# A two-layer graph attention kernel: other landing places and first loads, a later norm, and a residual added by POOL

## The chip, the cores and the metric

The kernel runs on one core of a Trainium2 chip. A core has five engines: TensorE (PE, its weight loads listed as PEld), VectorE (DVE), ScalarE (ACT), GpSimd (POOL) and SyncE (SP), which here only issues DMAs and waits. The metric is the device time of one execution in microseconds (us); lower is better.

## The reference

`x` is 4096 x 128, `adj` is a 4096 x 4096 int32 adjacency matrix of zeros and ones. Two attention layers follow one another, each with a residual and a layer norm.

```
h = x @ W_fc + b_fc
scores[i,j] = h[i].w_att[:128] + h[j].w_att[128:] + b_att       (where adj > 0, else -1e9)
x1 = layernorm(x + softmax(scores) @ h)

h1 = x1 @ W
e[i,j] = leaky_relu(h1[i].a[:128] + h1[j].a[128:], 0.01)        (where adj > 0, else -1e12)
out = layernorm(x1 + elu(softmax(e) @ h1))
```

## The kernel before

Rows are cut into 32 tiles of 128, four tiles to a group, eight groups. A group's columns are cut into four quarters of 1024, so the adjacency matrix comes in 32 steps (`STEPS`) of four pieces; a piece is 128 rows x 1024 int32, 512 KB, 4 KB for each partition.

**First layer (about the first 190 us).** SP issues the loads in the order of a list that `pieces()` makes. For every piece it picks a landing place: one of four tiles of `adj_sb` (4 KB for each partition in one run), a whole row tile of `store` that is not yet needed (tiles 24 to 31, also one run of 4 KB), or, while the last two groups are being filled, one quarter across the four tiles of such a group (`s >= 12`, four runs of 1 KB for each partition). SP waits on `converted` until the place has been read. DVE turns a piece into bytes (`convert`, L712), PE turns the bytes over (`turn_masks`, L1090), ACT writes them into `store` as the mask (`store_masks`, L470; the mask stays there for the second layer), ACT and DVE widen them (L479, L782) and PE adds up features with them (`aggregate`, L1103). After each group come `rows_back` on PE (L1118), sums and statistics on DVE (L791 to L820), a root on POOL (L381, L383) and `norm1` on ACT (L491).

**Second layer.** For each tile j of source rows, ACT makes features (L518) and, out of `grow_a`, the weights' excess in two parts (L523), DVE multiplies the mask in (L857), and PE multiplies (L1145): five of its eight groups in the first pass, three in the second (L1158). ACT and DVE work through a ring of two buffers, so ACT may start a part of tile j when PE has used that part of tile j-2. The order on each engine is written out by hand: the last two groups' `norm1`, the last group's sums, the exponentials of the last eight tiles (`exps(1)`), `hold`, `find_bad`, `shift_features` and `grow_out` stand between named tiles of the first pass. DVE runs its first 2 x `PLAIN` tiles written out, the rest in a loop.

**The end.** Groups 5, 6 and 7 end in halves of two tiles. `late_project` (PE L1192), `late_invert` (DVE L883, L884), `late_elu_parts` (ACT: exponential of two tiles into `y`, L556, then the positive part, L559), `late_finish` on DVE (L904 combines both, L906 adds the residual `x_sb`, L909 and L912 make the statistics), `late_roots` on POOL (L416, L419), `late_shifts` (DVE L918), the norm on ACT (L567) or, for the last tile, on DVE (L924), then the store.

Of the kernel before, what the change touches and what calls it, by code (L numbers as in the profile page):

```python
# [18 lines left out]
D = 128  # L19
# [34 lines left out]
EARLY = 6  # L54
PLAIN = 5
WARM = 6
FIRST = 3


SLOTS = 20  # L60


def slot_units(s):


    if s < 4:
        return {(s, c) for c in range(QUARTERS)}
    if s < 12:
        return {(TILES + s - 4, c) for c in range(QUARTERS)}
    g, c = divmod(s - 12, QUARTERS)  # L70
    return {(TILES + GROUP * g + t, c) for t in range(GROUP)}


def slot_open(s, k):


    if s < 4:
        return True
    if s < 12:
        return k // QUARTERS < GROUPS - 2 + (s - 4) // GROUP  # L80
    g, c = divmod(s - 12, QUARTERS)
    first = QUARTERS * (GROUPS - 2 + g)
    return first <= k <= first + c and k < STEPS - 1


def pieces():


    out, last = [], {}
    for k in range(STEPS):  # L90
        for t in range(GROUP):
            held = {s: max(last.get(u, -1) for u in slot_units(s)) for s in range(SLOTS) if slot_open(s, k)}
            s = min(held, key=lambda s: (held[s], s))
            for u in slot_units(s):
                last[u] = len(out)
            out.append((k, t, s, held[s] + 1))
    return out


def fast_path(nc, ident, flag, x, adj, out, w_fc, b_fc, w_att, b_att, w_gat, a_gat):  # L100
    x_rows, adj_rows, out_rows = views(x, adj, out)
    with ExitStack() as ctx:
# [87 lines left out]
        def landing(i):  # L190
            s = plan[i][2]
            if s < 4:
                return adj_sb[:, s, :]
            if s < 12:
                return store[:, TILES - 8 + s - 4, :].bitcast(I32)
            g, c = divmod(s - 12, QUARTERS)
            first = TILES - 8 + GROUP * g
            return store[:, first:first + GROUP, c * QW:(c + 1) * QW].bitcast(I32)

        def shaped(i, ap):  # L200

            return ap if plan[i][2] < 12 else ap.rearrange("p (a j) -> p a j", a=GROUP)

# [14 lines left out]
        def h_prep(p):  # L218
# [5 lines left out]
        w_landed, a_landed, bias_landed = sem("w_landed"), sem("a_landed"), sem("bias_landed")  # L224
        adj_landed = [sem(f"adj_landed{s}") for s in range(SLOTS)]
        ident_ready, ident16_ready, consts_ready, pool_step, warm_ready = (sem(n) for n in (
# [20 lines left out]
            "chain", "var_ready", "var_step", "rstd_ready", "shift_ready", "out_act", "out_dve", "out_done"))  # L247
        late_parts, late_var, late_root, late_rstd, late_shift, normed_act, normed_dve = (
            sem(n) for n in ("late_parts", "late_var", "late_root", "late_rstd", "late_shift", "normed_act", "normed_dve"))

# [49 lines left out]
        def slots(g):  # L300
            return banks[:, 2 * slot(g):2 * slot(g) + 2, :].rearrange("p a (b c) -> p (a b) c", b=2)
# [24 lines left out]
        def _(sp):  # L326
            sp.dma_start(w0, w_fc).then_inc(w_landed, 16)
            sp.dma_start(w1[:, 0:D], w_gat).then_inc(w_landed, 16)

            def load_x(g):  # L330
# [33 lines left out]
        def _(pool):  # L364
# [35 lines left out]
            def root(g):  # L400
# [10 lines left out]
                                        ).then_inc(shift_ready, 1)  # L411

            def late_roots(g, h):
                n = 2 * (g - NB) + h + 1
                pool.wait_ge(late_var, n)
                nc.gpsimd.tensor_tensor(var[:, pair(g, h)], mv[:, pair(g, h), 1], eps[:, 0:2], ALU.add  # L416
                                        ).then_inc(late_root, 1)
                pool.wait_ge(late_root, n)
                nc.gpsimd.tensor_tensor(rstd[:, pair(g, h)], var[:, pair(g, h)], minus_half[:, 0:2], ALU.pow  # L419
                                        ).then_inc(late_rstd, 1)  # L420
# [7 lines left out]
            for g in range(NB, GROUPS):  # L428
                for h in range(2):
                    late_roots(g, h)  # L430

# [5 lines left out]
        @block.scalar  # L437
        def _(act):
            act.dma_start(a_rows[0:2, :], w_att.rearrange("(s d) -> s d", s=2)).then_inc(a_landed, 16)
            act.dma_start(a_rows[2:4, :], a_gat.rearrange("(s d) o -> s (d o)", s=2)).then_inc(a_landed, 16)  # L440
# [112 lines left out]
            def late_elu_parts(g, h):  # L553
                act.wait_ge(linv_ready, NB + late_count(g, h))
                for n in (2 * h, 2 * h + 1):
                    last = nc.scalar.activation(y[:, GROUP * g + n, :], slots(g)[:, n, 0:D], ACT.Exp,  # L556
                                                scale=linv[:, GROUP * g + n:GROUP * g + n + 1])
                for n in (2 * h, 2 * h + 1):
                    last = nc.scalar.activation(positive(g)[:, n, :], slots(g)[:, n, 0:D], ACT.Relu,  # L559
                                                scale=linv[:, GROUP * g + n:GROUP * g + n + 1])  # L560
                last.then_inc(late_parts, 1)
# [89 lines left out]
            for j in range(2, 2 * PLAIN):  # L651
                first_share(j, j % 2)
                if j == 2:
                    norm1(GROUPS - 2)
                if j == 5:
                    norm1(GROUPS - 1)
                if j == 7:
                    exps(1)
                if j == 8:
                    for g in range(NB, GROUPS):  # L660
                        grow_out(g)
            act.wait_ge(nlow_ready, 2)
            act.wait_ge(low_ready, 2)
            act.wait_ge(fac_ready, 2)
            for j in range(2 * PLAIN, TILES):
                first_share(j, j % 2)
            second_share(0)
            second_share(1)
# [30 lines left out]
        def _(dve):  # L699
# [201 lines left out]
            def late_finish(g, h):  # L901
                yh = y[:, pair(g, h), :]
                dve.wait_ge(late_parts, 2 * (g - NB) + h + 1)
                chained(nc.vector.scalar_tensor_tensor(out=yh, in0=yh, scalar=1.0,  # L904
                                                       in1=positive(g)[:, 2 * h:2 * h + 2, :], op0=ALU.min, op1=ALU.add))
                chained(nc.vector.tensor_tensor(yh, yh, x_sb[:, pair(g, h), :], ALU.add))  # L906
                two = range(GROUP * g + 2 * h, GROUP * g + 2 * h + 2)
# [96 lines left out]
            for j in range(2, 2 * PLAIN):  # L1004
# [55 lines left out]
        def _(pe):  # L1060
# [500 lines left out]
```

## Time and profile before

| | us |
|---|---|
| median of 3 runs | 432.0 (431.87 to 432.43) |
| the profiled execution, its own time | 433.12 |
| its span from the first to the last instruction | 431.3 |
| PE busy | 410.6 (95%) |
| DVE busy | 337.6 (78%) |
| ACT busy | 342.2 (79%) |
| POOL busy | 61.6 (14%) |

The span is what the profile's views show. The execution's own time is 1.8 us longer than its span, and 1.1 us longer than the median of the runs. Differences between two stretches of the span can be carried over to the time as they are.

### The profile page before, as it was taken

Reading aid. Unit: us, or ns where it says so; the run is one execution under the profiler, and the core shown is the slowest. Engines: PE = TensorE matmul, PEld = TensorE weight load, DVE = VectorE, ACT = ScalarE, POOL = GpSimd, SP = SyncE. Lnnn points to the kernel's source line nnn. Section 1 sums busy time; section 2 is a strip of 40 time slices with the busy share of each in tenths; the row PEclk is TensorE's granted clock in tenths of the full one; section 3 lists DMA queues with packets and bytes.
Section 4 is the critical chain, followed back from the end, with each engine's and each line's share of the span. In section 5 each row is a group of like instructions: output and inputs, shape, how many; then the busy total and the mean of one; then the engine's idle time right before and its main releaser. Section 6 shows DMA issues by size and latency. Waiting matters only on the chain.

```text
span 431.3 us, 5526 instructions
## 1 busy us (share of the span) xinstructions
PE 410.6 (95%) x1817; PEld 254.5 (59%) x1817; DVE 337.6 (78%) x619; ACT 342.2 (79%) x436; POOL 61.6 (14%) x85
## 2 busy tenths in 40 slices
PE   7899999999999898999989999999999999999991
PEld 5787888788878686864444444444444444444440
DVE  2898898989889797887695767676767999899264
ACT  2788889889898878798697777878787998999165
POOL 1000020303021101040300000000000006545232
PEclk9999999999999999999999999999999999999997
DMA  7999999999999999400000000000000000000011
GB/s 264 396 406 410 408 408 408 410 407 409 408 410 398 393 366 386 165 2 0 0 0 1 2 0 0 0 0 2 0 0 2 0 0 2 26 24 24 24 49 53
DMA packets 26941, 71.82 MB, mean 167 GB/s; under 512 B 2329, under 2 KB 11807, under 8 KB 26911
## 3 DMA queue, kind: packets, MB, share of 16 engines
q1 hardware_dynamic: 26896, 71.44, 43.1%
q8 instruction: 16, 0.26, 0.3%
q14 instruction: 15, 0.11, 0.1%
q10 hardware_dynamic: 14, 0.00, 0.0%
HBM read 69.34 MB, written 2.10 MB: 166 GB/s over the span
## 4 chain that ended last, share of the span: by engine, by line
PE 77%; DMA 9%; DVE 6%; ACT 4%; issue 2%; POOL 1%; SPq 0%; POOLq 0%; DVEq 0%; ACTq 0%
PE banks L1145 27%; PE banks L1103 20%; PE banks L1158 19%; DMA store<-in_adj 6%; PE banks L1090 5%; DMA adj_sb<-in_adj 2%; DVE mask L712 2%; DVE ring L857 2%; PE banks L1118 1%; PE banks L1075 1%; PE banks L1179 1%; DMA x_sb<-in_x 1%; ACT x_sb L491 1%; ACT ring L523 1%; PE banks L1136 1%
## 5 line engine op out<-in xcount | busy, mean ns | idle before, releaser
L1145 PE MATMUL banks<-ring,feats_all 128*128 128x512 f32 x300 | 129.3, 592 | 1.2 <-DVE ring L857 1.2
L1103 PE MATMUL banks<-ring,feat 128*128 128x512 f32 x512 | 125.9, 397 | 0.5 <-ACT ring L479 0.4
L857 DVE SCALAR_TENSOR_TENSOR ring<-ring,store 128x1536 f32<-128x1536 f32 x65 | 94.4, 1492 | 40.5 <-ACT ring L523 40.2
L523 ACT ACTIVATE ring<-grow_a,minus,fac 128x1536 f32<-128x1536 f32 x64 | 92.8, 1453 | 23.7 <-PE banks L1145 22.2
L1103 PEld LDWEIGHTS banks<-ring,feat 128*128 128x128 f32 x512 | 93.5, 188 | 19.5 <-DVE feat L773 0.5
L1145 PEld LDWEIGHTS banks<-ring,feats_all 128*128 128x128 f32 x300 | 56.8, 190 | 72.8 <-issue 64.8
L1158 PE MATMUL banks<-deep_ring,feats_all 128*128 128x512 f32 x180 | 78.7, 593 | 0.0
L470 ACT COPY store<-banks 128x2048 uint16<-128x2048 uint16 x31 | 57.8, 1866 | 21.4 <-PE banks L1090 21.4
L479 ACT CAST ring<-store 128x1024 fp32r<-128x1024 uint8 x62 | 63.3, 1049 | 1.1 <-PE banks L1103 0.4
L1158 PEld LDWEIGHTS banks<-deep_ring,feats_all 128*128 128x128 f32 x180 | 33.6, 190 | 39.3 <-issue 38.7
L857 DVE SCALAR_TENSOR_TENSOR deep_ring<-deep_ring,store 128x1536 f32<-128x1536 f32 x30 | 51.1, 1746 | 4.7 <-ACT deep_ring L523 4.7
L712 DVE TENSOR_SCALAR mask<-store 128x1024 uint8<-128x1024 int32 x78 | 51.0, 687 | 3.9 <-DMA store<-in_adj 3.3
L782 DVE CAST ring<-store 128x1024 fp32r<-128x1024 uint8 x66 | 45.1, 688 | 8.9 <-ACT store L470 7.0
L523 ACT ACTIVATE deep_ring<-grow_b,minus,fac 128x1536 f32<-128x1536 f32 x30 | 48.0, 1675 | 0.9 <-PE banks L1158 0.9
L1090 PE MATMUL banks<-ident,mask 128*128 128x128 bf16 x512 | 38.2, 221 | 5.9 <-DVE mask L712 5.8
L1090 PEld LDWEIGHTS banks<-ident,mask 128*128 128x128 bf16 x512 | 30.0, 98 | 15.6 <-DVE mask L712 8.2
L712 DVE TENSOR_SCALAR mask<-adj_sb 128x1024 uint8<-128x1024 int32 x50 | 33.1, 687 | 3.2 <-DMA adj_sb<-in_adj 3.0
L403 POOL TENSOR_TENSOR var<-mv,eps 128x4 f32<-128x4 f32 x5 | 8.1, 1621 | 162.2 <-DVE mv L898 162.2
L381 POOL TENSOR_TENSOR var<-mv,eps 128x4 f32<-128x4 f32 x8 | 5.4, 677 | 180.6 <-DVE mv L814 180.6
L491 ACT ACTIVATE x_sb<-y,shift,rstd 128x128 f32<-128x128 f32 x32 | 13.2, 484 | 2.9 <-DVE shift L820 2.9
L518 ACT ACTIVATE feats_all<-x_sb,nlow,low 128x127 f32<-128x127 f32 x30 | 14.4, 479 | 0.0
L383 POOL TENSOR_TENSOR rstd<-var,minus_half 128x4 f32<-128x4 f32 x8 | 13.1, 1635 | 0.6
(150 smaller groups left out, 293.6 us busy)
## 6 DMA issues: line engine op xcount, KB each, us to landing
store<-in_adj SPq DMA_DIRECT2D x78, 512.0 KB, 12.6
adj_sb<-in_adj SPq DMA_DIRECT2D x50, 512.0 KB, 12.5
x_sb<-in_x SPq DMA_DIRECT2D x4, 512.0 KB, 7.5
out_x<-y SPq DMA_DIRECT2D x5, 256.0 KB, 2.1
out_x<-y SPq DMA_DIRECT2D x6, 128.0 KB, 2.0
store<-in_L_gnn_W_fc SPq DMA_DIRECT2D x1, 64.0 KB, 1.9
store<-in_L_gnn_W SPq DMA_DIRECT2D x1, 64.0 KB, 1.9
store<-in_L_gnn_b_fc ACTq DMA_DIRECT2D x2, 0.5 KB
```

Source lines behind the costliest of these rows:

```text
L470: nc.scalar.copy(store[:, rows(g), c * QW:(c + 1) * QW].bitcast(U16), turned[:, k % 2].rearrange("p t q l -> p t (q l)").bitcast(U16)).the ...
L479: nc.scalar.copy(ring_slot(n), masks(k, n)).then_inc(grown_act, 1)
L491: last = nc.scalar.activation(x_sb[:, GROUP * g + n, :], y1[:, n, :], ACT.Identity, bias=shift1[:, n:n + 1], scale=rstd1[:, n:n + 1])
L518: nc.scalar.activation(to[:, 0:D - 1], x_sb[:, j, 0:D - 1], ACT.Identity, bias=nlow[:, j:j + 1], scale=low[:, j:j + 1])
L523: nc.scalar.activation(to, source, ACT.Relu, bias=minus1[:, :], scale=fac[:, j:j + 1]).then_inc(excess_ready, 1)
L712: nc.vector.tensor_scalar(shaped(i, mask8[:, i % 6, :]), landing(i), 0.0, float(MASK_BYTE), ALU.is_gt, ALU.mult).then_inc(converted, 1)
L782: nc.vector.tensor_copy(ring_slot(n), masks(k, n)).then_inc(grown_dve, 1)
L857: nc.vector.scalar_tensor_tensor(out=r, in0=r, scalar=1.0, in1=m, op0=ALU.add, op1=ALU.mult).then_inc(weights_ready, 1)
L1090: last = nc.tensor.transpose(turned[:, k % 2, t, m, :], rows_[:, m * P:(m + 1) * P], ident16[:, :])
L1103: last = nc.tensor.matmul(acc[:, g % 2, :], feat[:, 2 * q + b, part, :], ring1[:, n, b * GROUP * P:(b + 1) * GROUP * P], start=(q == 0 and ...
L1145: ins = nc.tensor.matmul(acc_of(g), feats(j), ring[u][c][:, at_:at_ + BANK], start=j == 0, stop=last)
L1158: ins = nc.tensor.matmul(acc_of(g), feats(j), late_ring(j)[:, (g - NB) * BANK:(g - NB + 1) * BANK], start=j == 0, stop=j == TILES - 1)
```

## The change

- The two weight loads `w_fc` and `w_gat` are issued by ACT, ahead of ACT's four small loads, instead of by SP ahead of the loads of `x`.
- The landing places become a table, `PLACES`. Whole row tiles of a group may be used one step of four pieces longer. A group being filled has two places of two tiles x two quarters (two runs of 2 KB for each partition), one of four tiles x quarter 1 and one of four tiles x quarter 3 (four runs of 1 KB), in place of four of four tiles x one quarter.
- In the second layer's first pass `norm1` of the last group moves from after tile 5 to after tile 7 on ACT, its `shifts1` on DVE from 5 to 6, `total` and `hold` from 6 to 8, `exps(1)` from 7 to 10, `shift_features(1)` from 7 to 11, `find_bad` from 8 to 10, `spread_sources` on PE from 6 to 10, `grow_out` of the last three groups from 8 to 13. `PLAIN` is 6 instead of 5.
- In the last three groups ACT makes the positive part first and the exponential second, POOL adds `x_sb` to the positive part in place (`late_residual`, two tiles at a time), and DVE drops its addition.

```diff
-PLAIN = 5
+PLAIN = 6
+def places():
+    rows = [(t, 1, 0, QUARTERS) for t in range(TILES - 2 * GROUP, TILES)]
+    rest = []
+    for first in (TILES - 2 * GROUP, TILES - GROUP):
+        rest += [(first, 2, 2, 2), (first + 2, 2, 2, 2), (first, GROUP, 1, 1), (first, GROUP, 3, 1)]
+    return rows + rest
+PLACES = places()
+SLOTS = 4 + len(PLACES)
 def slot_units(s):
     if s < 4:
         return {(s, c) for c in range(QUARTERS)}
-    if s < 12:
-        return {(TILES + s - 4, c) for c in range(QUARTERS)}
-    g, c = divmod(s - 12, QUARTERS)
-    return {(TILES + GROUP * g + t, c) for t in range(GROUP)}
+    first, tiles, quarter, quarters = PLACES[s - 4]
+    return {(TILES + t, c) for t in range(first, first + tiles) for c in range(quarter, quarter + quarters)}
-def slot_open(s, k):
+def slot_open(s, k, t):
     if s < 4:
         return True
-    if s < 12:
-        return k // QUARTERS < GROUPS - 2 + (s - 4) // GROUP
-    g, c = divmod(s - 12, QUARTERS)
-    first = QUARTERS * (GROUPS - 2 + g)
-    return first <= k <= first + c and k < STEPS - 1
+    first, _, quarter, quarters = PLACES[s - 4]
+    filled = k - QUARTERS * (first // GROUP)
+    if quarters == QUARTERS:
+        return filled <= 0
+    if quarter == 3:
+        return filled == 3 and (k < STEPS - 1 or t < 2)
+    return 1 <= filled <= quarter
...
         @block.sync
-            sp.dma_start(w0, w_fc).then_inc(w_landed, 16)
-            sp.dma_start(w1[:, 0:D], w_gat).then_inc(w_landed, 16)
...
         @block.gpsimd
+            def late_residual(g, h):
+                ph = positive(g)[:, 2 * h:2 * h + 2, :]
+                pool.wait_ge(late_pos, late_count(g, h))
+                nc.gpsimd.tensor_tensor(ph, ph, x_sb[:, pair(g, h), :], ALU.add).then_inc(late_base, 1)
             for g in range(NB, GROUPS):
                 for h in range(2):
+                    late_residual(g, h)
+                for h in range(2):
                     late_roots(g, h)
...
         @block.scalar
+            act.dma_start(w0, w_fc).then_inc(w_landed, 16)
+            act.dma_start(w1[:, 0:D], w_gat).then_inc(w_landed, 16)
             act.dma_start(a_rows[0:2, :], ...)
...
             def late_elu_parts(g, h):
                 act.wait_ge(linv_ready, NB + late_count(g, h))
                 for n in (2 * h, 2 * h + 1):
+                    last = nc.scalar.activation(positive(g)[:, n, :], slots(g)[:, n, 0:D], ACT.Relu, scale=...)
+                last.then_inc(late_pos, 1)
+                for n in (2 * h, 2 * h + 1):
                     last = nc.scalar.activation(y[:, GROUP * g + n, :], slots(g)[:, n, 0:D], ACT.Exp, scale=...)
-                for n in (2 * h, 2 * h + 1):
-                    last = nc.scalar.activation(positive(g)[:, n, :], slots(g)[:, n, 0:D], ACT.Relu, scale=...)
                 last.then_inc(late_parts, 1)
...
                 first_share(j, j % 2)
                 if j == 2:
                     norm1(GROUPS - 2)
-                if j == 5:
+                if j == 7:
                     norm1(GROUPS - 1)
-                if j == 7:
+                if j == 10:
                     exps(1)
-                if j == 8:
-                    for g in range(NB, GROUPS):
-                        grow_out(g)
             act.wait_ge(nlow_ready, 2)
...
             for j in range(2 * PLAIN, TILES):
                 first_share(j, j % 2)
+                if j == 13:
+                    for g in range(NB, GROUPS):
+                        grow_out(g)
...
             def late_finish(g, h):
                 yh = y[:, pair(g, h), :]
-                dve.wait_ge(late_parts, 2 * (g - NB) + h + 1)
+                dve.wait_ge(late_base, late_count(g, h))
+                dve.wait_ge(late_parts, late_count(g, h))
                 chained(nc.vector.scalar_tensor_tensor(out=yh, in0=yh, scalar=1.0,
                                                        in1=positive(g)[:, 2 * h:2 * h + 2, :], op0=ALU.min, op1=ALU.add))
-                chained(nc.vector.tensor_tensor(yh, yh, x_sb[:, pair(g, h), :], ALU.add))
...
-                if j == 5:
+                if j == 6:
                     shifts1(GROUPS - 1)
-                if j == 6:
+                if j == 8:
                     total(GROUPS - 1)
                     hold(1)
-                if j == 7:
+                if j == 10:
+                    find_bad()
+                if j == 11:
                     shift_features(1)
-                if j == 8:
-                    find_bad()
...
                 first_share(j, j % 2)
-                if j == 6:
+                if j == 10:
                     for g in range(NB, GROUPS):
                         spread_sources(g)
```

## Rows read from the trace of the kernel before

**Rows 1.** The page: busy shares, then the span in 40 slices of 10.8 us.

```profile
PE 410.6 (95%) x1817; PEld 254.5 (59%) x1817; DVE 337.6 (78%) x619; ACT 342.2 (79%) x436; POOL 61.6 (14%) x85
...
DMA  7999999999999999400000000000000000000011
GB/s 264 396 406 410 408 408 408 410 407 409 408 410 398 393 366 386 165 2 0 0 0 1 2 0 0 0 0 2 0 0 2 0 0 2 26 24 24 24 49 53
```

**Rows 2.** Chain that ended last, first layer: start us, us, what.

```profile
96.83 3.72 PE banks L1103 x16
...
116.92 3.71 PE banks L1103 x16
...
132.08 1.02 PE banks L1103 x5
133.10 13.09 DMA store<-in_adj
...
159.18 10.05 DMA adj_sb<-in_adj
...
170.40 3.72 PE banks L1103 x16
```

**Rows 3.** Windows: length, busy us (count) of PE, PEld, DVE, ACT, POOL; clock, DMA share, GB/s.

```profile
130.00:132.00 2.00, 2.00 (x27) 1.95 (x26) 1.97 (x6) 1.31 (x2) 0.00 (x0) 1.00 1.04 410
156.00:158.00 2.00, 2.00 (x15) 1.50 (x14) 2.00 (x4) 1.97 (x3) 0.00 (x0) 1.00 1.10 349
132.00:170.00 38.00, 34.17 (x230) 27.23 (x229) 32.24 (x77) 30.04 (x31) 6.40 (x10) 1.00 1.05 383
```

**Rows 4.** Timeline of the first 7 us: start us, us, instruction, idle time before it.

```profile
0.75 0.39 SPq L327 DMA_DIRECT2D store<-in_L_gnn_W_fc  x1
...
1.67 0.99 SPq L331 DMA_DIRECT2D x_sb<-in_x  x2
...
5.73 1.12 PE L1067 MATMUL banks<-ident,x_sb 128*128 128x128 f32 x4 [1.16 <-DMA x_sb<-in_x]
...
6.89 0.59 ACT L452 COPY store<-banks 128x512 f32<-128x512 f32 x1 [2.83 <-PE banks L1067]
```

**Rows 5.** Timeline around tiles 3 to 6 of the second layer's first pass.

```profile
199.82 17.33 PE L1145 MATMUL banks<-ring,feats_all 128*128 128x512 f32 x40
...
204.80 2.89 DVE L857 SCALAR_TENSOR_TENSOR ring<-ring,store 128x1536 f32<-128x1536 f32 x2
...
208.97 1.62 POOL L381 TENSOR_TENSOR var<-mv,eps 128x4 f32<-128x4 f32 x1 [18.85 <-DVE mv L814]
210.67 1.86 POOL L383 TENSOR_TENSOR rstd<-var,minus_half 128x4 f32<-128x4 f32 x1
...
212.76 1.65 ACT L491 ACTIVATE x_sb<-y,shift,rstd 128x128 f32<-128x128 f32 x4 [2.92 <-DVE shift L820]
...
218.38 4.53 PE L1145 MATMUL banks<-ring,feats_all 128*128 128x512 f32 x10 [1.23 <-DVE ring L857]
...
231.13 2.96 ACT L523 ACTIVATE ring<-grow_a,minus,fac 128x1536 f32<-128x1536 f32 x2 [0.87 <-PE banks L1145]
```

**Rows 6.** Chain that ended last, the end of the last group.

```profile
422.15 0.63 ACT y L556 x2
422.78 0.53 ACT ring L559 x2
423.32 0.44 DVE y L904
423.79 0.44 DVE y L906
...
425.36 0.44 DVE y L906
...
426.67 0.20 POOL var L416
```

**Rows 7.** POOL's groups by line and form: busy us, mean ns, idle time before.

```profile
L407 POOL TENSOR_TENSOR rstd<-var,minus_half 128x4 f32<-128x4 f32 x5 | 6.4, 1285 | 0.4
...
L416 POOL TENSOR_TENSOR var<-mv,eps 128x2 f32<-128x2 f32 x6 | 1.4, 226 | 18.6 <-DVE mv L912 18.6
L370 POOL CAST ident<-ident 128x128 bf16<-128x128 f32 x1 | 0.3, 291 | 0.1
L372 POOL MEMSET eps<- 128x4 f32 x1 | 0.1, 102 | 0.0
```

More of the change, by code:

```diff
@@ L54 @@
 EARLY = 6
-PLAIN = 5
+PLAIN = 6
 WARM = 6
 FIRST = 3
-SLOTS = 20
+def places():
[6 more added lines that the diff above has]
+SLOTS = 4 + len(PLACES)
 def slot_units(s):
@@ L91, in pieces @@
         for t in range(GROUP):
-            held = {s: max(last.get(u, -1) for u in slot_units(s)) for s in range(SLOTS) if slot_open(s, k)}
+            held = {s: max(last.get(u, -1) for u in slot_units(s)) for s in range(SLOTS) if slot_open(s, k, t)}
             s = min(held, key=lambda s: (held[s], s))
@@ L193, in landing @@
                 return adj_sb[:, s, :]
[L194 to L198, printed above, removed]
+            first, tiles, quarter, quarters = PLACES[s - 4]
+            if tiles == 1:
+                return store[:, first, :].bitcast(I32)
+            return store[:, first:first + tiles, quarter * QW:(quarter + quarters) * QW].bitcast(I32)
         def shaped(i, ap):
-            return ap if plan[i][2] < 12 else ap.rearrange("p (a j) -> p a j", a=GROUP)
+            s = plan[i][2]
+            tiles = 1 if s < 4 else PLACES[s - 4][1]
+            return ap if tiles == 1 else ap.rearrange("p (a j) -> p a j", a=tiles)
         turned = banks[:, 0:4, :].rearrange("p b c -> p (b c)").bitcast(BF16).rearrange(
@@ L224, in fast_path @@
         w_landed, a_landed, bias_landed = sem("w_landed"), sem("a_landed"), sem("bias_landed")
-        adj_landed = [sem(f"adj_landed{s}") for s in range(SLOTS)]
+        adj_landed = {s: sem(f"adj_landed{s}") for s in sorted({p[2] for p in plan})}
         ident_ready, ident16_ready, consts_ready, pool_step, warm_ready = (sem(n) for n in (
@@ L247, in fast_path @@
             "chain", "var_ready", "var_step", "rstd_ready", "shift_ready", "out_act", "out_dve", "out_done"))
-        late_parts, late_var, late_root, late_rstd, late_shift, normed_act, normed_dve = (
-            sem(n) for n in ("late_parts", "late_var", "late_root", "late_rstd", "late_shift", "normed_act", "normed_dve"))
+        late_parts, late_pos, late_base, late_var, late_root, late_rstd, late_shift, normed_act, normed_dve = (
+            sem(n) for n in ("late_parts", "late_pos", "late_base", "late_var", "late_root", "late_rstd", "late_shift",
+                             "normed_act", "normed_dve"))
         def rows(g):
@@ L555, in late_elu_parts @@
                 for n in (2 * h, 2 * h + 1):
+                    last = nc.scalar.activation(positive(g)[:, n, :], slots(g)[:, n, 0:D], ACT.Relu,
+                                                scale=linv[:, GROUP * g + n:GROUP * g + n + 1])
+                last.then_inc(late_pos, 1)
+                for n in (2 * h, 2 * h + 1):
                     last = nc.scalar.activation(y[:, GROUP * g + n, :], slots(g)[:, n, 0:D], ACT.Exp,
-                                                scale=linv[:, GROUP * g + n:GROUP * g + n + 1])
-                for n in (2 * h, 2 * h + 1):
-                    last = nc.scalar.activation(positive(g)[:, n, :], slots(g)[:, n, 0:D], ACT.Relu,
                                                 scale=linv[:, GROUP * g + n:GROUP * g + n + 1])
```

## The prediction

> **What bounds the kernel now.** I read the page first. PE is busy for 95% of the span, and the DMAs run at their full rate for the first 16 of 40 slices and then stop [rows 1]. So there is a loading stretch up to about 175 us, where either the loads or the engines can be last, then two passes of pure work, and an end in which every engine has gaps.
>
> The chain that ended last separates these. Up to 132 us it runs through PE: one step of the first layer to the same place four steps on takes 116.92 - 96.83 = 20.09 us, that is 5.02 us a step [rows 2]. A step loads 2.10 MB, which takes 5.1 us at 410 GB/s [rows 3], so the engines are a little faster than the loads and eat up the head start. From 133.10 to 169.23 us the chain is three waits for pieces of `adj`; PE takes 170.40 - 132.08 = 38.32 us for seven steps, where its own pace asks for 7 x 5.02 = 35.2 us [rows 2]. That 3.1 us is what earlier landings can give at most. Behind 170.40 us the chain is work again, so a stage that ends earlier moves all that follows by the same time.
>
> In that same stretch the rate falls from 410 to 349 GB/s while the DMA engines are no less busy (share 1.04 and 1.10) [rows 3]: the queue is not empty, the bytes move less well. The list in the code says why: from piece 100 on, ten pieces land as four runs of 1 KB for each partition instead of one of 4 KB.
>
> In the second layer's first pass the timeline shows PE without a gap over tiles 2 to 5, 4.29 us a tile by its 40 rows, and one stall of 1.23 us before tile 6 [rows 5]. The chain's last pieces are ACT, DVE and POOL with PE done [rows 6].
>
> **The weight loads on ACT's queue.** Two issues leave SP, so the loads of `x` and every piece behind them are issued 1.67 - 0.75 = 0.92 us earlier [rows 4]. The weights' 128 KB still have to move, now at the same time as `x`: 0.32 us at 410 GB/s [rows 3]. Net 0.60 us; bounds 0 (the shared start takes all of it) and 0.92 us (the weights move in the gap before the first bytes of `x`). ACT's five small loads, and its first work behind them, go back by two issues, at most 0.92 us. ACT's first copy starts at 6.89 us after 2.83 us of idle time [rows 4], which covers that. PE wants the small loads before it turns `x` over, and it waited for `x` until 5.73 us [rows 4]; if they now land last, the engines start no earlier. That costs the end of the stage nothing, since the loads end it and the engines have the faster pace.
>
> **The landing places.** Going through the list by hand: of the ten pieces with 1 KB runs (100 to 102, 111 to 115, 120, 121) two keep such a place, four (112 to 115) get whole row tiles, and four (100, 101, 120, 121) get two runs of 2 KB. A piece takes 1.28 us at 410 GB/s and 1.50 us at 349 [rows 3], so each cost 0.22 us extra: 2.2 us. The 38 us at 383 GB/s say 38 x (1 - 383/410) = 2.5 us [rows 3], which agrees. The trace has no piece of 2 KB runs; it is bounded by 0 and 0.22 us, and as it makes a third of the additional runs I take 0.07 us. After: 2 x 0.22 + 4 x 0.07 = 0.72 us, a saving of 1.5 us; bounds 0.9 (2 KB as bad as 1 KB) and 1.8 us (as good as 4 KB). That some pieces may be issued earlier I cost at nothing: the DMA engines had work all the time (share 1.05 over 38 us) [rows 3].
>
> Both together bring the last landings 2.1 us forward, less than the 3.1 us that PE can follow. I take 2.1 us, bounds 0.9 and 2.7.
>
> **The order in the second layer.** PE's stall before tile 6 goes back through DVE to ACT: ACT waited 2.92 us for the shift of group 7 and then spent 1.65 us on its norm [rows 5], all ahead of tile 6's excess. The shift was late because POOL's two instructions took 1.62 and 1.86 us from 208.97 us on [rows 5]. Put two tiles later, the wait is gone: the root is ready at 212.53 us, and ACT comes to the norm about 218 us. The norm's 1.65 us remain. Tile 4's first mask is done at 204.80 + 2.89/2 = 206.3 us and PE takes that tile at 199.82 + 2 x 4.29 = 208.4 us, 2.1 us later [rows 5]; that lead hides 1.65 us, and ACT gets back 0.87 us with each tile [rows 5]. One new wait: after tile 11 ACT wants `shift_features(1)`, which now stands behind tile 11's masks on DVE. ACT stands for about a mask and a half, 1.5 us, less the 0.87 us that it idles anyway: 0.6 us late, inside the lead. `grow_out` after tile 13 (three copies, about as much as the norm) is covered in the same way, and `find_bad`, `total` and `hold` lie in DVE's idle time; if the lead were gone, each would cost its excess over 0.87 us. So 1.23 us, bounds 0 (the stall comes back elsewhere) and 1.23.
>
> **The end.** On the chain DVE's addition stands twice, 423.79 and 425.36 us, and the next instruction starts 0.46 us after it [rows 6]: 0.92 us go. POOL's addition comes in. It starts when the positive part is done, which is now first, so beside it runs the exponential of 0.53 us that DVE waits for anyway. Its duration is not in the trace. POOL takes 0.10 us for a tiny instruction and 0.29 us for one input of 128 elements, so 1.5 ns an element [rows 7]: 256 elements with one input 0.48 us, with two at worst twice the slope, 0.87 us. I take 0.65 us. The first half's addition then ends about 0.2 us after the exponential, with the hand-over; the second half's runs while DVE makes the first half's statistics. So 0.92 - 0.2 = 0.7 us, bounds 0.9 (0.48 us) and 0.4 us (0.87 us). POOL's root of the first half, now queued behind the second addition, is needed later than that.
>
> A rule speaks against this part. POOL's adds of four numbers took 1.62 us beside DVE's masking and 0.23 us (two numbers) at the end of the kernel, where DVE does less [rows 5, 7]; two-input work of DVE seems to hold POOL up. The Trainium skill, "SBUF — State Buffer", section "Who interferes with whom", says that a DVE instruction with two SBUF inputs and a GpSimd instruction that reads SBUF exclude each other, the second one waiting for all of the first. The rows agree. By that rule the second addition could wait for DVE's combining instruction of 0.44 us [rows 6]; it has about that much room before DVE wants it, so the sum would be 0.3 to 0.7 us instead of 0.7. "GPSIMD Engine Reference", section "Performance versus the Vector engine", gives about 2.6 cycles at 1.2 GHz for each element of such an addition, an estimate of 0.56 us for 256, inside the bounds.
>
> **Sum.** 2.1 + 1.2 + 0.7 = 4.0 us: the profiled execution would go from 433.12 to 429.1. The runs' median is 1.1 us lower, so 428.0 us. Bounds added: 0.9 + 0 + 0.4 = 1.3 us and 2.7 + 1.2 + 0.9 = 4.8 us.
>
> **Rivals.**
> - *The engines hold the loading stretch.* DVE is busy 1.97 and 2.00 of 2 us there [rows 3]; if its own pace in the last steps is 5.3 us and not 5.02, seven steps take 37.1 us, and the stage gains 1.2 us or, with the steps behind, 0.8. Against it: PE stood for 3.8 of 38 us [rows 3]. 432.0 - 0.8 - 1.9 = 429.3 us.
> - *The stall moves.* ACT's wait after tile 11 or the norm after tile 7 meets a shorter lead than I read. 432.0 - 2.1 - 0.7 = 429.2 us.
> - *The loads do not gain.* The small loads come behind `x`, the 2 KB runs are as slow as those of 1 KB, and a fetch of code falls in. 432.0 - 1.9 = 430.1 us.
> - *Slower: POOL's addition is held up.* In the last group the two additions stand one behind the other on POOL, from 422.78 us on, and DVE combines the second half behind the second one. Without loss it may do so as late as 425.36 us, where its own addition of that half starts now, 2.6 us later [rows 6]. With d us for each addition the end so costs 2d - 2.6 us. POOL's power of four numbers took 1.29 us in the mean beside a busy DVE [rows 7]; an addition of that and 0.65 us, 1.9 us, would cost 1.2 us. The gains of the other parts, 3.3 us, are eaten up at d = 2.9 us, and past 3.4 us the kernel is slower by more than 0.2%, some 433 us. Against it: at the end DVE has little to do beside POOL, and POOL's adds there took 0.23 us [rows 7].
>
> **How the numbers follow.** Forecast 0.55 (428.0, its own range 427.2 to 428.8); engines hold 0.17; stall moves 0.10; loads do not gain 0.08; POOL held up 0.05; and 0.05 that landings gain the full 3.1 us, 427.0. The range 426.8 to 430.0 leaves out POOL held up and the loads that do not gain, 0.13, and some of the spread of the others. What a measurement can tell from no change is about 0.2%, 0.9 us; only POOL held up, or two mishaps together, get to 431.1. Faster 0.88, same 0.06, slower 0.06.
>
> **What would show it.** Loads: `x` issued at 0.75 us, no window from 132 to 165 us below about 370 GB/s except around two pieces, PE's idle time there down from 3.8 to below 2 us, and the place of 170.40 at 168.3. Second layer: no idle time of PE between the first tile and the last, ACT's norm of group 7 with no wait. End: POOL's additions of 0.5 to 0.9 us each, and 426.67 (POOL's last root) nearer to PE's last product by 0.7 us. I am wrong if windows at 2 KB runs stay near 350 GB/s, if DVE waits for `late_base` by more than 0.5 us, or if PE stops at tiles 8 to 14.

## The result and the profile after

| | before | after |
|---|---|---|
| median of the runs, us | 432.22 (431.79 to 432.91) | 429.36 (428.73 to 430.35, 6 runs) |
| ratio, 95% interval | | 0.9935 [0.9918, 0.9953] |
| profiled execution, own time / span | 433.12 / 431.3 | 429.6 / 427.8 |

The kernel is 2.86 us faster. The forecast was 428.0 us; the measured time lies 1.4 us above it, inside the range (426.8 to 430.0) but outside the likeliest case's own range (427.2 to 428.8).

The page of the changed kernel: busy shares, then the span in 40 slices, then two lines of the list of DMA issues (size, median us from issue to landing).

```profile
PE 411.2 (96%) x1817; PEld 255.5 (60%) x1817; DVE 333.9 (78%) x613; ACT 342.1 (80%) x436; POOL 67.2 (16%) x91
...
DMA  8999999999999999500000000000000000000012
GB/s 296 393 408 410 408 408 409 409 408 410 408 409 405 398 398 316 212 2 0 0 1 2 0 0 0 0 0 2 0 0 2 0 0 2 26 25 25 25 37 66
...
store<-in_L_gnn_W_fc ACTq DMA_DIRECT2D x1, 64.0 KB, 3.0
store<-in_L_gnn_W ACTq DMA_DIRECT2D x1, 64.0 KB, 4.3
```

Beside [rows 1], DVE has lost six instructions and POOL has gained six, as the diff says. The two weights now take 3.0 and 4.3 us to land.

Windows of the changed kernel, columns as in [rows 3].

```profile
130.00:132.00 2.00, 2.00 (x10) 1.64 (x9) 0.80 (x2) 2.00 (x2) 0.00 (x0) 1.00 1.03 410
156.00:158.00 2.00, 2.00 (x11) 1.62 (x10) 1.97 (x5) 1.97 (x3) 0.00 (x0) 1.00 1.01 402
132.00:170.00 38.00, 37.59 (x265) 30.66 (x264) 35.37 (x84) 32.47 (x34) 6.55 (x10) 1.00 1.01 378
```

The stretch that moved bytes at 349 GB/s now moves them at 402. PE's idle time from 132 to 170 us falls from 3.8 to 0.4 us. But the average over that stretch did not rise: it is 378 GB/s, against 383 before. From 162 to 170 us four windows of 2 us show 332, 319, 292 and 254 GB/s here, and 303 to 334 in a second profile of the same kernel (after_again, below), where a kernel with the new landing places alone (only_places, below) has 371 to 406. SP issues these loads later than there, piece 120 at 162.43 us instead of 161.04.

The chain that ended last, changed kernel: its beginning, the later part of the first layer, and the end (start us, us, what).

```profile
2.82 4.91 DMA b_att_sb<-in_L_gnn_b_att
...
8.04 1.05 PE banks L1087 x4
...
119.69 3.71 PE banks L1123 x16
...
139.79 3.72 PE banks L1123 x16
...
149.19 3.83 PE banks L1123 x16
...
166.33 7.82 DMA adj_sb<-in_adj
...
175.76 3.65 PE banks L1123 x16
...
189.90 6.87 PE banks L1165 x16
...
420.78 0.73 POOL ring L426
...
421.54 0.44 DVE y L925
...
425.19 0.49 ACT y L587
```

In [rows 2] the chain left PE at 133.10 us and ran through three loads, of which [rows 2] shows two. The third is this one:

```profile
146.94 11.13 DMA store<-in_adj
```

Now the chain stays on the engines up to 166 us, and only one load of `adj` is left. The chain begins with a small load that no row of before had on it.

Timeline of the changed kernel's first 9 us.

```profile
0.76 0.99 SPq L340 DMA_DIRECT2D x_sb<-in_x  x2
...
5.55 0.28 DVE L737 TENSOR_REDUCE row_mean<-store 128x1 f32<-128x128 f32 x1 [4.39 <-DMA store<-in_L_gnn_W]
...
7.78 0.27 PE L1225 MATMUL banks<-ident,store 5*128 5x5 f32 x1 [1.46 <-DMA b_att_sb<-in_L_gnn_b_att]
...
7.97 1.11 PE L1087 MATMUL banks<-ident,x_sb 128*128 128x128 f32 x4
```

`x` is issued at 0.76 us, 0.91 us earlier than in [rows 4]. But PE turns it over at 7.97 us, 2.24 us later than before, since it waits for `b_att`, whose load took 4.91 us.

PE's timeline at the start of the second layer, and the last group's end, changed kernel.

```profile
189.74 7.03 PE L1165 MATMUL banks<-ring,first_feats 128*128 128x512 f32 x16
...
199.21 38.79 PE L1165 MATMUL banks<-ring,feats_all 128*128 128x512 f32 x90
...
420.78 0.73 POOL L426 TENSOR_TENSOR ring<-ring,x_sb 128x256 f32<-128x256 f32 x1 [2.00 <-ACT ring L575]
421.10 0.64 ACT L575 ACTIVATE ring<-banks,linv 128x128 f32<-128x128 f32 x2
421.54 0.42 DVE L925 SCALAR_TENSOR_TENSOR y<-y,ring 128x256 f32<-128x256 f32 x1 [1.05 <-POOL ring L426]
421.60 0.66 ACT L579 ACTIVATE y<-banks,linv 128x128 f32<-128x128 f32 x2
421.82 0.73 POOL L426 TENSOR_TENSOR ring<-ring,x_sb 128x256 f32<-128x256 f32 x1 [0.31 <-ACT ring L575]
```

PE runs 90 matmuls without a gap where [rows 5] had the stall before tile 6. At the end DVE waits for POOL's addition until 421.54 us, some 0.3 us beyond the exponential (420.60 + 0.63 = 421.23).

**Where the time came from.** The stages are cut at four places of the trace: the start of the second layer's first product, of the second pass's first product and of its last product, and the end of the last norm.

| us | first layer | first pass | second pass | end | end of last norm |
|---|---|---|---|---|---|
| before | 190.34 | 141.01 | 88.54 | 8.47 | 428.36 |
| after | 189.74 | 139.54 | 88.54 | 7.86 | 425.68 |
| gained | 0.60 | 1.47 | 0 | 0.61 | 2.68 |
| forecast | 2.1 | 1.23 | 0 | 0.7 | 4.0 |

The order and the end came out near the forecast. The loads and landing places gave 0.6 us instead of 2.1. That is what the experiments had to explain.

### The profile page after: what moved, and what is told of

Read it like the earlier page. It is cut to its first block, busy times and chain, and to the rows that moved or that the text cites. A ratio compares the mean times of both kernels' runs of the same rounds, so it can differ in the third digit from the quotient of the medians.

```text
span 427.8 us, 5522 instructions
## 1 busy us (share of the span) xinstructions
PE 411.2 (96%) x1817; PEld 255.5 (60%) x1817; DVE 333.9 (78%) x613; ACT 342.1 (80%) x436; POOL 67.2 (16%) x91
## 4 chain that ended last, share of the span: by engine, by line
PE 86%; DVE 4%; DMA 3%; issue 2%; ACT 2%; POOL 0%; ACTq 0%; POOLq 0%; DVEq 0%
PE banks L1165 32%; PE banks L1123 22%; PE banks L1178 19%; PE banks L1110 6%; DVE mask L732 2%; DMA adj_sb<-in_adj 2%; PE banks L1095 2%; PE banks L1138 1%; DVE ring L802 1%; DMA b_att_sb<-in_L_gnn_b_att 1%; PE banks L1199 1%; PE banks L1087 1%; PE banks L1156 1%; PE banks L1212 1%; ACT ring L498 1%
## 5 line engine op out<-in xcount | busy, mean ns | idle before, releaser
L390 POOL TENSOR_TENSOR var<-mv,eps 128x4 f32<-128x4 f32 x8 | 5.4, 676 | 179.8 <-DVE mv L834 179.8
```

## The experiments

The theory after the result: the small loads now share the DMA engines with `x` and land late, the engines start late, and they then hold the first layer, so that the earlier landings can't be used. The rival: single late landings (in the profile after, one piece lands 2.82 us behind the one ahead of it, inside the 7.82 us of the chain above) took the gain, and the late start costs nothing.

This table has what all profiles of the study show, in us. "First aggregate" is when PE's first `aggregate` starts. "Lag" is how long after a piece's landing its conversion on DVE starts; "last lands" is piece 127, the last one. A kernel with neither the new loads nor the new places has the first layer of before.

| kernel | weights on | places | first aggregate | piece 95 lands, lag | piece 123 lands, lag | last lands | first layer ends |
|---|---|---|---|---|---|---|---|
| before | SP | old | 23.34 | 135.62, 0.27 | 174.51, 0.02 | 179.80 | 190.34 |
| only_order | SP | old | 23.22 | 135.27, 0.40 | 174.32, 0.02 | 179.42 | 189.91 |
| norm_alone | SP | old | 24.38 | 135.34, 1.49 | 174.19, 0.02 | 179.22 | 189.93 |
| only_loads | ACT | old | 26.39 | 135.28, 3.58 | 174.08, 0.02 | 179.11 | 189.75 |
| only_places | SP | new | 23.09 | 135.32, 0.28 | 172.68, 0.02 | 177.69 | 188.64 |
| no_loads | SP | new | 23.87 | 135.30, 1.06 | 172.68, 0.02 | 177.89 | 188.67 |
| shared_add | SP | new | 23.77 | 135.25, 0.98 | 172.64, 0.02 | 178.12 | 188.65 |
| rows_only | SP | whole rows only | 22.52 | 135.74, 0.27 | 174.55, 0.02 | 180.39 | 190.14 |
| split_loads | one on each | new | 24.61 | 135.50, 1.58 | 172.82, 0.07 | 177.85 | 188.78 |
| after | ACT | new | 26.11 | 135.34, 3.31 | 174.15, 0.02 | 179.37 | 189.74 |
| after_again | ACT | new | 26.22 | 135.37, 3.38 | 172.64, 1.17 | 179.16 | 189.41 |
| no_tail | ACT | new | 25.20 | 135.36, 2.27 | 172.65, 0.03 | 177.66 | 188.61 |
| twice_added | ACT | new | 25.50 | 135.24, 2.70 | 172.57, 0.42 | 177.95 | 188.61 |
| small_first | ACT, last | new | 29.42 | 137.33, 4.55 | 176.22, 0.71 | 182.57 | 192.50 |

In all fourteen profiles the first layer ends 15.6 to 16.0 us after DVE starts to convert piece 123 (its landing plus its lag). In eleven of them that start follows the landing by at most 0.07 us, so the landing holds the stage there; in after_again, twice_added and small_first DVE comes to the piece later, and the engines hold it. Nothing waits for the last landings: pieces 124 to 127 are converted 0.8 us or more after they land in every profile.

**The changed kernel once more (after_again).** No edit; it shows what varies between two profiles of one kernel.

> The changed kernel once more, unchanged, for a second trace and beside the others on one chip. Theory S (the small loads on ACT's queue land behind x): PE again turns x over only at about 8.0 us, and the first layer runs at the engines' pace. Rival G (a gap in the landings took the rest of the gain): the late gap of 2.8 us between two pieces near 171 us comes back in the same place, and the time is again 2.9 us below the kernel before. If the gap is chance and not of the kernel, it is absent here, the profiled first layer ends 1 to 1.5 us sooner, and the runs spread by about as much.

Measured: 429.54 us, ratio 0.9944 [0.9931, 0.9957]. The pieces that landed late in the first profile land in their turn here (piece 123 at 172.64 us, not 174.15), but DVE isn't there: the conversion of piece 123 starts 1.17 us after its landing, at 173.81 us, against 174.17 in the first profile. The first layer ends only 0.33 us sooner, where 1 to 1.5 us were expected of a gap by chance. From 120 us to the end of the first layer the chain names no load at all. Where after's chain has the load of 7.82 us, here it has (start us, us, what)

```profile
169.38 3.83 PE banks L1123 x16
173.21 0.89 PE banks L1138 x8
```

So in after the late landing cost 0.3 to 0.4 us beyond the late engines, and the rival in its strong form, that the late start costs nothing, fell. This profile has a gap of 2.79 us as well, ahead of piece 126, but DVE converts that piece only 1.93 us after it has landed.

**The weights back on SP (no_loads), or one on each queue (split_loads).**

```diff
 @block.sync
+    sp.dma_start(w0, w_fc).then_inc(w_landed, 16)
+    sp.dma_start(w1[:, 0:D], w_gat).then_inc(w_landed, 16)   # not in split_loads
 @block.scalar
-    act.dma_start(w0, w_fc).then_inc(w_landed, 16)
-    act.dma_start(w1[:, 0:D], w_gat).then_inc(w_landed, 16)  # kept in split_loads
```

> The changed kernel with the two weight loads back on SP. Theory S: PE turns x over at 5.7 us instead of 8.0, the engines are 2.3 us ahead and the loads are last again; pieces land about 1 us later than in the changed kernel but without most of the 1 KB runs, so piece 123 lands at about 173.1 us and the kernel takes 432.2 - 1.4 - 1.5 - 0.6 = 428.7 us, some 0.7 us less than the changed kernel. Rival G: the engines' start does not matter, the gap stays, and the kernel is 0 to 1 us slower than the changed one, 429.4 to 430.4 us.

> The changed kernel with one weight load on SP ahead of x and one on ACT ahead of the small loads: x is issued 0.45 us later than in the changed kernel, the small loads 0.45 us sooner. Theory S (small loads that share the engines with x come late): they still meet x; PE turns x over between 5.7 and 8.0 us, and the first layer ends between the kernel with both loads on SP (first product of the second layer at 188.67 us) and the changed one (189.4 to 189.7). If two issues less are enough, PE starts by 6.3 us, the loads end the stage and it ends at 188.2 us. Rival (the number of loads on ACT does not matter, only that x is early): PE at 8.0 us as in the changed kernel.

Measured: no_loads 429.50 us, 0.9941 [0.9926, 0.9956]; split_loads 429.32 us, 0.9933 [0.9919, 0.9946]. By its time no_loads lies in the rival's range and not at the 428.7 us of the theory, and neither kernel can be told from the changed one by it. The traces tell them from two of the four profiles with the changed loads: the first layer ends at 188.67 and 188.78 us, 0.6 to 1.1 us sooner than in after and after_again, and the last norm at 424.61 and 424.70 us instead of 425.68 and 425.35. But no_tail and twice_added, which have the loads of after, end it at 188.61 us; their first aggregate starts at 25.20 and 25.50 us, not at 26.11 and 26.22. So the late start costs something in two of these four profiles only. In no_loads the chain runs through loads again (start us, us, what):

```profile
138.25 12.40 DMA store<-in_adj
...
151.41 11.04 DMA store<-in_adj
...
188.83 6.87 PE banks L1166 x16
```

With the engines early enough, the landings hold the stage. The medians can't show such a difference well: from the end of the last norm to the end of the span, the last store took 2.15 us in after and 3.24 us in after_again, with nothing changed, and from 2.15 to 3.64 us over all profiles.

**One part of the change alone (only_loads, only_places).** Each is before with the loads' or the landing places' part of the diff, nothing else.

> The kernel before with only the two weight loads moved to ACT's queue. Theory S: PE turns x over at about 8.0 us, 2.3 us later than before; the pieces land about 1 us sooner, and as the 1 KB runs still slow the last ones, the loads end the stage: 0 to 1.0 us faster than before, 431.2 to 432.2 us. Rival (the small loads are not late by themselves): PE starts at 5.2 us or sooner and the kernel is 0.6 to 0.9 us faster.

> The kernel before with only the new landing places. Forecast of the prediction: 1.5 us less (0.9 to 1.8), 430.7 us, with piece 123 landing at about 173.0 us instead of 174.5 and windows of 2 KB runs near 390 GB/s. Rival (2 KB runs as bad as 1 KB): 0.9 us less. Rival G (a landing gap appears with the new places): 0 to 0.5 us less.

Measured: only_loads 431.87 us, 0.9990 [0.9981, 0.9999]; only_places 430.94 us, 0.9969 [0.9958, 0.998], 1.41 us below the 432.35 us of before in the same set of runs. The windows of only_places (columns as in [rows 3]):

```profile
156.00:158.00 2.00, 1.93 (x18) 1.38 (x16) 2.00 (x5) 1.48 (x2) 0.00 (x0) 1.00 1.03 408
132.00:170.00 38.00, 35.52 (x238) 28.40 (x237) 33.49 (x78) 31.36 (x34) 6.45 (x10) 1.00 1.03 397
```

The chain of only_places (start us, us, what):

```profile
138.30 12.39 DMA store<-in_adj
...
151.44 10.99 DMA store<-in_adj
...
188.80 4.31 PE banks L1156 x10
```

The places alone bring the last landing from 179.1 to 179.8 us (four profiles with the old places) to 177.69 and move the end of the stage by 1.3 to 1.7 us. The loads alone change the last landing by less than the profiles differ, although `x` is issued 0.9 us earlier: piece 28 lands at 48.29 us instead of 49.1 to 49.4, but by piece 95 the lead is gone (135.28 against 135.27 to 135.62).

**The small loads first, then the weights, all on ACT (small_first).**

```diff
-    act.dma_start(w0, w_fc).then_inc(w_landed, 16)
-    act.dma_start(w1[:, 0:D], w_gat).then_inc(w_landed, 16)
...
     act.dma_start(b_att_sb[0:1, :], b_att)...
+    act.dma_start(w0, w_fc).then_inc(w_landed, 16)
+    act.dma_start(w1[:, 0:D], w_gat).then_inc(w_landed, 16)
```

> The changed kernel with ACT's four small loads issued first and the two weight loads behind them. Theory S: what is issued later shares with x, so now the weights are late (DVE's sum over the first weight and PE's turn of it start at 6 to 7 us instead of 5.6), and PE turns x over at 7 to 8.5 us: no gain over the changed kernel. Rival (only the tiny loads suffer, being many small packets): PE starts at 5.7 to 6.3 us and the first layer ends 0.7 to 1.2 us sooner.

Measured: 433.86 us, 1.0037 [1.0023, 1.005], slower than before. Its chain begins with (start us, us, what)

```profile
2.59 8.02 DMA store<-in_L_gnn_W
...
10.74 0.45 PE banks L1222
```

A load of 64 KB took 8.02 us here, where it took 1.9 us ahead of `x` in before. The first aggregate starts 3.2 to 3.3 us later than in after_again and after, and the first layer ends 2.8 to 3.1 us later. The landings come later too (piece 95 by 2.0 us), but DVE lags 4.55 us behind them there and 0.71 us at piece 123, so they are not what holds the stage. This is the clearest evidence that the engines' start sets the end of the stage when it is late enough.

**Whole rows only (rows_only).** The no_loads kernel with `rest += []`, so that every piece lands in runs of 4 KB and there are eight fewer places.

> The changed kernel with the weight loads on SP and only whole rows as landing places, none inside a group being filled: every piece is one run of 4 KB, but from piece 116 on a piece can be issued only three conversions ahead. If run length alone is what the places bring, pieces 100 to 115 land every 1.28 us and the last ones keep that pace, the first layer ending at 188.3 us or sooner. If the number of places matters, the last twelve pieces land every 1.5 to 2 us and the first layer ends 2 to 6 us later than with the table.

A single run: 430.67 us. Its first layer ends at 190.14 us, 1.5 us later than no_loads, though no piece has short runs. That lies between the two expectations (188.3 us or sooner, or 2 to 6 us later). Its chain has two loads of 5.78 and 5.07 us from 162.95 us on: they are issued late, for want of a free place. So the number of places counts as well as the length of the runs.

**The order alone (only_order), and one norm of it alone (norm_alone).** only_order has the second layer's part of the diff; norm_alone is before with one line moved.

```diff
-                if j == 5:
-                    norm1(GROUPS - 1)
                 if j == 7:
+                    norm1(GROUPS - 1)
                     exps(1)
```

> The kernel before with only the new order of the second layer's first pass. From first to last product of that pass 139.54 us instead of 141.01, as in every kernel with the new order so far, and the first layer and the end as before: 1.5 us less. Rival (the stall went with something else of the change): 141.0 us.

> The kernel before with one move of that order alone: the last group's norm goes from after tile 5 to after tile 7 on ACT, all else stays where it was. If that one wait was the stall and nothing hangs on the norm, the pass takes 139.5 us. If the other moves were needed, DVE now waits after tile 6 for the norm's sum (total), the masks of tile 7 come about 1 us late and the pass takes 140.3 to 141 us.

A single run each: 431.31 and 431.56 us. The first pass takes 139.54 us in only_order, as in every kernel with the order, and 139.59 us in norm_alone, against 141.01 us in every kernel without it. DVE's timeline in norm_alone:

```profile
212.46 2.92 DVE L856 SCALAR_TENSOR_TENSOR ring<-ring,store 128x1536 f32<-128x1536 f32 x2 [0.15 <-ACT ring L523]
219.58 0.69 DVE L824 TENSOR_REDUCE sd<-x_sb 128x4 f32<-128x512 f32 x1 [4.20 <-ACT x_sb L491]
```

DVE stands 4.20 us for the norm, because `total` was left after tile 6; PE loses 0.05 us by it. So the norm's place is the part that pays; the other moves of the order are worth 0.05 us.

**The end (no_tail, twice_added, shared_add).** no_tail is after with the end of before. twice_added has a second, useless addition of the residual on POOL ahead of each. shared_add is no_loads with the first half's addition on DVE, ahead of its combining, and the second half's on POOL.

```diff
# twice_added, late_residual
+                nc.gpsimd.tensor_tensor(ph, ph, x_sb[:, pair(g, h), :], ALU.add).then_inc(late_first, 1)
+                pool.wait_ge(late_first, late_count(g, h))
# shared_add, late_finish
-                dve.wait_ge(late_base, late_count(g, h))
+                if h == 0:
+                    ph = positive(g)[:, 0:2, :]
+                    dve.wait_ge(late_pos, late_count(g, h))
+                    chained(nc.vector.tensor_tensor(ph, ph, x_sb[:, pair(g, h), :], ALU.add))
+                else:
+                    dve.wait_ge(late_base, g - NB + 1)
```

> The changed kernel with the end as before (exponential first, DVE adds the residual). If POOL's addition brings what the two traces say, the time from PE's last product to the last norm goes back from 7.86 to 8.47 us and the kernel is 0.6 us slower than the changed one; everything ahead of 417 us stays. Rival: the shorter end is only the other order on ACT or a different store, then it stays near 7.9 us.

> The changed kernel with POOL adding the residual twice, one addition behind the other, so that its work for a half is 1.5 us instead of 0.73 (the output holds the residual twice in the last three groups). The prediction's price 2d - 2.6 us against the kernel before gives +0.3 to +0.4 us for d of 1.5: the time from PE's last product to the last norm is 8.8 to 8.9 us, against 8.47 before and 7.86 after. Rival (POOL's work is hidden, DVE's or ACT's own pace sets the end): it stays below 8.2 us.

> The changed kernel with both weight loads on SP and the residual shared out: in each of the last three groups DVE adds it to the first half's positive part, while ACT still makes the exponential that DVE would wait for, and POOL adds it to the second half, while DVE makes the first half's statistics. If the 0.3 us for which DVE waits for POOL in the first half is what POOL's addition costs on the path, the time from PE's last product to the last norm falls from 7.86 to 7.55 us, and the kernel is 0.3 us faster than with both additions on POOL: 429.2 us, spread by the last store. Rival (DVE's addition is in the way of what follows it): 7.9 to 8.3 us.

Measured: no_tail 429.64 us, 0.9942 [0.9927, 0.9957]; twice_added (a single run) 430.92 us; shared_add 429.78 us, 0.9941 [0.9926, 0.9956]. The end takes 8.46 us in no_tail, 9.15 in twice_added, 7.77 in shared_add, against 7.86 in after. Timeline of twice_added:

```profile
421.13 0.72 POOL L428 TENSOR_TENSOR ring<-ring,x_sb 128x256 f32<-128x256 f32 x1
421.21 0.93 DVE L929 SCALAR_TENSOR_TENSOR y<-y,ring 128x256 f32<-128x256 f32 x1 [1.84 <-POOL ring L430]
```

DVE's combining started 0.08 us into an addition of POOL and took 0.93 us instead of 0.42. That adds to the two additions themselves, and the end came out 0.25 to 0.35 us above the 8.8 to 8.9 us that the prediction's formula (2d - 2.6 us) gives. Timeline of shared_add:

```profile
420.23 0.42 DVE L930 SCALAR_TENSOR_TENSOR y<-y,ring 128x256 f32<-128x256 f32 x1 [0.16 <-ACT y L579]
...
420.73 0.72 POOL L429 TENSOR_TENSOR ring<-ring,x_sb 128x256 f32<-128x256 f32 x1 [3.04 <-ACT ring L575]
...
421.49 0.43 DVE L930 SCALAR_TENSOR_TENSOR y<-y,ring 128x256 f32<-128x256 f32 x1
```

The first half is combined sooner, and then the second half waits for POOL's addition (420.73 + 0.72 = 421.45): 0.09 us gained where 0.3 was expected. No version of the study is faster than the changed kernel by more than the runs scatter.

## Why the prediction was right or wrong

**The loads: wrong, and this is the step that failed.** The text saw that the small loads might land last and said: "That costs the end of the stage nothing, since the loads end it and the engines have the faster pace." It costs nothing in two of the four profiles with the changed loads and new places, and 0.7 to 1.1 us in the other two. Over the table of the experiments, kernels with the new places and all their places kept end the first layer at 188.6 to 188.8 us while the first aggregate starts by 25.5 us, and 163.1 to 163.6 us after the first aggregate when that starts later: 26.11 gives 189.74, 26.22 gives 189.41, 29.42 gives 192.50. The engines have the faster pace, but it is not enough: DVE's lag behind the landing fell from 7.64 us at piece 28 to 3.31 at piece 95 and was still 1.07 us at piece 115. In no_tail it was 0.04 us there, and the stage ended at 188.61.

What the end of the stage hangs on is the conversion of piece 123, and that starts when the piece has landed and DVE has come to it. In only_places both are so at 172.71 us, and the stage ends 15.9 us later. In after_again the piece has landed as early, at 172.64, but DVE comes to it at 173.81, and the stage ends 0.77 us later. In after the piece lands at 174.15 us, 1.5 us out of its turn, and is converted at once. By the pace of after_again DVE would have come to it at about 173.7 us (an estimate: its first aggregate is 0.11 us earlier). So of the 1.1 us by which after ends this stage later than only_places, some 0.7 are the late start's and some 0.4 the late landing's.

**The loads' own term: mis-sized.** 0.60 us net was forecast for the landings (bounds 0 to 0.92). Nothing of it was left at piece 95, which lands at 135.24 to 135.37 us with the weights on ACT and at 135.25 to 135.62 with them on SP (without small_first and rows_only). It was lost in single intervals of 1.7 to 2.3 us between two landings, instead of 1.28: from piece 28 to piece 95 the profiles with the weights on ACT have two of them (twice_added one), those with them on SP one (norm_alone none). Others end between 142 and 149 us in 13 of the 14 profiles.

Their cause is open, but the traces have a candidate, which the prediction's third rival named, a fetch of code. Over all profiles 53 such intervals (above 1.62 us) end before 170 us. In 46 of them, or at most 1.5 us ahead, starts a DMA packet that the profile calls `instruction`, of 8 or 16 KB; a stretch as long has one in about 31 of 100 cases elsewhere. Most of these packets, 159 of 221 from 20 to 170 us, have no such interval beside them, so that they make the gaps is not shown.

**The small loads' price: too low.** They were said to go back by two issues, at most 0.92 us. The issue of `b_att` did move by 0.94 us (1.88 to 2.82); its landing then took 4.91 us in after and 5.42 in after_again, beside the traffic of `x`, and PE turned `x` over 2.24 and 2.89 us later than in before. Over all profiles that turn starts at 5.50 to 6.80 us with both weights on SP (seven) and at 7.61 to 8.62 with them on ACT ahead of the small loads (five). The rival "the engines hold the loading stretch" named the right end at 429.3 us, by a slower pace of DVE; it came about by a later start.

**The landing places: right.** 1.5 us was forecast. With the new places the last piece lands at 177.66 to 178.12 us where the engines are early enough (six profiles, mean 177.86), with the old ones at 179.11 to 179.80 (four, mean 179.39): 1.53 us; piece 123, on which the end of the stage hangs, lands 1.6 us earlier in the mean of the same profiles. The prices were near too: from landing to landing, single gaps apart, a piece with 2 KB runs took 1.33 to 1.38 us at pieces 100 and 101 (0.05 to 0.10 us extra, 0.07 taken) and 1.22 to 1.35 at 120 and 121, one with 1 KB runs mostly 1.40 to 1.51 (0.12 to 0.23, 0.22 taken). One reading did not hold: the prediction took the average rate over 132 to 170 us (383 GB/s) as a second measure of the same loss, and after the change that average is 378, while the landings gained what was forecast. Its sign that no window up to 165 us falls below about 370 GB/s failed too (332 from 162 to 164 us).

**The two together: not added.** Averaged over all profiles, the first layer ends at 190.06 us with the old loads and places (three), at 188.69 with the new places and a weight or both on SP (four), and at 189.09 with the whole change (four). So the places gain 1.4 us and the loads then cost 0.4 in the mean (0 to 1.1 us in single profiles), a gain of 1.0 us for 2.1 forecast. With the 1.47 and 0.61 us below that makes 3.1 us, near the 2.86 us of the medians; the 1.1 us that is missing from the first layer is what the sum of 4.0 us had too much.

**The order: right, somewhat small.** 1.23 us was forecast, 1.47 measured. The trace's idle time before tile 6 [rows 5] understates the stall, probably since the profile models the ends of matmuls; the length of the pass, from first product to first product, has all of it. No new wait reached PE: even the 4.20 us for which DVE stood in norm_alone cost it no more than 0.05 us.

**The end: right.** 0.7 us was forecast, 0.61 measured, and no_tail gives it back. POOL's addition took 0.73 us, where 0.65 was taken, inside 0.48 to 0.87, and DVE waits 0.3 us for it instead of 0.2.

**The rule that spoke against it.** In after an addition of POOL started at 421.82 us, 0.28 us into DVE's combining, and took 0.73 us, no longer than the one with DVE idle; in twice_added DVE, coming second, took 0.93 instead of 0.42 us. The Trainium skill, "SBUF — State Buffer", section "Who interferes with whom", says that the second of the two waits for all of the first. twice_added agrees with it nearly: 0.64 us of POOL's addition were left when DVE's instruction started, and 0.64 + 0.42 would be 1.06 us. after does not show it in the other direction, where the overlap left was 0.14 us and spans on POOL are rough. The slower rival (POOL held up for 3.4 us) did not come about.

## What to carry to other kernels

Before a load is moved to another queue, look at what it will share the DMA engines with: here the small loads that the first engine work needs were worth more ahead of the large ones than the large ones 0.9 us earlier. The slack that engines have over a whole stage of loads is one store for all changes of that stage; two gains that each hold alone may both draw on it. A stall is better read from the length of the stage, first product to first product, than from the idle time shown before one instruction.

## What was not expected of the hardware

- Small loads that were issued beside `x` or behind it landed late: 64 KB took 3.0 and 4.3 us beside it, or 8.02 us behind it in small_first, against 1.9 us ahead of it; the few bytes of `b_att` took 4.6 to 5.4 us behind it.
- One kernel's last store took 2.15 us in one profile and 3.24 in another. A gain of less than 1 us is better read from the end of the last norm.
- Landings in a full queue, 1.28 us apart, have single gaps of 1.7 to 2.8 us, most of them beside a packet that the profile calls `instruction`, and one of them between 142 and 149 us in 13 of 14 profiles.
